# Edge weights products on two row halves of the array, and matmuls on zeros before a register load

## What was changed

The hidden features are laid out so that of two neighbouring tiles the first lies on partitions 0 to 48 and the second on 64 to 112 (`HALF` is 64); the weights matrix is loaded twice, onto the same two ranges. Each group's `hidden` is loaded by two transfers of four tiles each, where it was one of eight, and in pieces of 128 columns. In the second tensor pass, twelve matmuls on a matrix of zeros (112 columns each, into the part of bank 6 that holds no sums) stand in `scatter` after its waits and ahead of its register loads.

```diff
+BUSY = 12
+HALF = EP // 2
...
-        hidden = sb("hidden", [D48 + 1, 2, G * EP])
+        hidden = sb("hidden", [EP, 2, G * EP])
...
-        wfc2 = [sb(f"wfc2_{n}", [D48 + 1, W2]) for n in range(2)]
+        wfc2 = [sb(f"wfc2_{n}", [EP, W2]) for n in range(2)]
...
-            load(wfc2[0][:, :], fc0w2)
-            load(wfc2[1][:, :], fc1w2)
+            for v in range(2):
+                load(wfc2[0][HALF * v:HALF * v + D48 + 1, :], fc0w2)
+                load(wfc2[1][HALF * v:HALF * v + D48 + 1, :], fc1w2)
...
-                            sp.dma_start(hidden[0:D48, s, :], hidden_of[n * D48:(n + 1) * D48,
-                                                                       wide_group(2 * i + s)]).then_inc(q.hidden_in[s], 16)
+                            for v in range(2):
+                                sp.dma_start(
+                                    hidden[HALF * v:HALF * v + D48, s, 0:G // 2 * EP].rearrange("p (u e) -> p u e", e=EP),
+                                    hidden_of[n * D48:(n + 1) * D48, wide_group(2 * i + s)].rearrange(
+                                        "p (u v e) -> p u v e", v=2, e=EP)[:, :, v, :]).then_inc(q.hidden_in[s], 16)
...
+                    if name == "ten2":
+                        for _ in range(BUSY):
+                            M.matmul(bank(6)[:, HI * F:512], zb[:, 0:EP], zb[:, 0:512 - HI * F],
+                                     start=False, stop=False, skip_group_check=True)
...
-                    pe.wait_ge(q.hidden_in[s], earlier_dma[name] + 16 * i + 16)
+                    pe.wait_ge(q.hidden_in[s], 2 * earlier_dma[name] + 32 * i + 32)
...
-                            j = 2 * u + v
-                            last = M.matmul(bank(2 + 2 * (u % 2) + v)[:, 0:W2], hidden[:, s, j * EP:(j + 1) * EP],
-                                            wfc2[n][:, :], start=True, stop=True)
+                            rows = slice(HALF * v, HALF * v + D48 + 1)
+                            last = M.matmul(bank(2 + 2 * (u % 2) + v)[:, 0:W2], hidden[rows, s, u * EP:(u + 1) * EP],
+                                            wfc2[n][rows, :], start=True, stop=True)
```

More of the change, by code:

```diff
@@ L301, in gnn_kernel @@
         earlier_dma = {name: 16 * SSTEPS * (0 if name == "gcn2" else turn) for name, turn in turn_of.items()}
-        N_LOADS = 1 + 2 + len(brow) + 1 + 2 + KB * 5
+        N_LOADS = 1 + 2 + len(brow) + 1 + 4 + KB * 5
         EDGE_LOADS = ((src_i, src), (dst_i, dst), (w_in, eweight), (type_i, etype))
```

## What the kernel has to compute

```python
def _edge_weights(edge_attr, w1, b1, w2, b2):
    h = jax.nn.relu(edge_attr @ w1 + b1)
    return h @ w2 + b2
...
w = _edge_weights(edge_attr, fc0_w1, fc0_b1, fc0_w2, fc0_b2)      # (E, 320)
x = node_attr[dst]
msg_s = jnp.einsum('ei,eij->ej', x, wa) * inv
msg_v = jnp.einsum('ei,eij,ec->ejc', x, wb, sh1) * inv
out = _seg_mean(msg, src, N)
...
w = _edge_weights(edge_attr, fc1_w1, fc1_b1, fc1_w2, fc1_b2)      # (E, 320)
path_a = jnp.einsum('ei,eij->ej', s, wa)
path_b = jnp.einsum('eic,ec,eij->ej', v, sh1, wb) * float(1.0 / np.sqrt(3.0))
node1 = _seg_mean(msg, src, N)
```

## Baseline

| What | Before |
|---|---|
| Time, median of 3 runs | 8251.21 us (8246.0 to 8260.82) |
| Profiled execution's own time | 8250.27 us |
| Its span | 8248.5 us |
| TensorE matmul busy | 6446.3 us (78%) |
| VectorE busy | 5145.9 us (62%) |
| Weights products (L985), busy in both tensor passes | 1969.2 us in 3776 instructions |
| Weights products, first and last start | 4657.0 us and 7378.7 us |
| Share of the chain that ended last: TensorE, L985 | 68%, 23% |

### One profiled run, no edit

How to read it: one execution, slowest core, us unless ns; L and a number is a source line. 1 busy time by engine, 2 the same in 40 slices (tenths; PEclk the granted TensorE clock), 3 DMA queues, 4 the chain that set the end, 5 groups by cost and what they waited for, 6 DMA issues and landing times.

```text
span 8248.5 us, 159714 instructions
## 1 busy us (share of the span) xinstructions
PE 6446.3 (78%) x42178; PEld 4126.7 (50%) x42189; DVE 5145.9 (62%) x8797; ACT 3329.1 (40%) x8343; POOL 2598.5 (32%) x3632
## 2 busy tenths in 40 slices
PE   4444449997666667776777799999989999986776
PEld 1222224443444435554555566666656666655555
DVE  8666663335886765555555566666667777766555
ACT  0333333342111116665666433333333333335665
POOL 1777770001333331111111233333333333321111
PEclk8667665665555555555555555555556666656666
DMA  4111115564332211111111111111111111112221
GB/s 169 48 48 48 48 47 170 188 192 157 123 123 69 62 47 42 42 41 32 42 41 42 37 38 40 40 38 40 38 36 40 42 41 41 42 32 40 44 44 38
DMA packets 399512, 522.67 MB, mean 63 GB/s; under 512 B 169435, under 2 KB 169975, under 8 KB 399480
## 3 DMA queue, kind: packets, MB, share of 16 engines
q1 hardware_dynamic: 342264, 418.69, 18.2%
q10 hardware_dynamic: 32128, 77.83, 2.6%
q0 software_dynamic: 25088, 25.74, 0.9%
HBM read 356.50 MB, written 165.58 MB: 63 GB/s over the span
## 4 chain that ended last, share of the span: by engine, by line
PE 68%; issue 15%; POOL 9%; DVE 4%; DMA 2%; ACT 1%; DVEq 0%; SPq 0%; ACTq 0%; another core or an unknown queue 0%; POOLq 0%
PE ps L985 23%; PE ps L943 20%; PE ps L974 10%; POOL sorted_cells L494 9%; PE ps L871 4%; PE ps L937 3%; PE ps L969 2%; PE ps L863 2%; DVE prod L1516 1%; DMA cell<-sorted_cells 1%; PE ps L882 1%; PE ps L959 1%; PE ps L782 1%; PE ps L860 1%; DMA lo_rows<-lo_out 0%
## 5 line engine op out<-in xcount | busy, mean ns | idle before, releaser
L943 PE MATMUL ps<-parts,turned 128*128 x16992 | 1705.2, 269 | 386.6 <-issue 364.5
L609 ACT ACTIVATE od<-iota,lo_ring 128x128 bf16<-128x128 f32 x4720 | 1443.4, 388 | 1393.3 <-PE ps L964 412.5
L985 PE MATMUL ps<-wfc,hidden 49*128 49x320 f32 x3776 | 1969.2, 691 | 25.8 <-DVE prod L1516 25.7
L943 PEld LDWEIGHTS ps<-parts,turned 128*128 128x128 bf16 x16992 | 1395.7, 120 | 914.7 <-issue 708.3
L985 PEld LDWEIGHTS ps<-wfc,hidden 49*128 49x128 f32 x3776 | 1070.5, 297 | 565.5 <-issue 457.2
L531 POOL TENSOR_TENSOR rest<-message,pieces 128x128 f32<-128x128 f32 (+1 forms) x826 | 518.4, 628 | 2589.4 <-ACT pieces L684 2589.4
L1516 DVE TENSOR_TENSOR prod<-ps,chosen 128x640 f32<-128x640 f32 x944 | 776.6, 823 | 791.1 <-PE ps L985 786.5
L526 POOL TENSOR_TENSOR prod<-prod 128x640 f32<-128x640 f32 x472 | 689.3, 1460 | 1715.2 <-DVE prod L1516 1715.2
L974 PE MATMUL ps<-spr,od 128*128 128x240 bf16 x3776 | 822.1, 397 | 247.8 <-issue 193.4
L494 POOL DMA_INDIRECT sorted_cells<-cell,row_at x784 | 823.2, 1050 | 398.6 <-issue 246.8
L684 ACT CAST pieces<-message 128x128 bf16<-128x128 f32 (+1 forms) x826 | 249.6, 302 | 1430.3 <-DVE message L1442 608.2
(11 more groups left out here) (241 smaller groups left out, 6837.1 us busy)
## 6 DMA issues: line engine op xcount, KB each, us to landing
turned<-turned_src SPq DMA_DIRECT2D x472, 256.0 KB, 2.6
lo_wide<-lo_rows SPq DMA_DIRECT2D x236, 256.0 KB, 3.6
turned<-turned_dst SPq DMA_DIRECT2D x236, 256.0 KB, 2.9
hidden_all<-prod ACTq DMA_DIRECT2D x118, 384.0 KB, 4.1
hidden<-hidden_all SPq DMA_DIRECT2D x236, 192.0 KB, 3.0
sorted_cells<-blank ACTq DMA_DIRECT2D x2, 15104.0 KB, 68.5
cell<-sorted_cells SPq DMA_DIRECT2D x118, 256.0 KB, 4.1
turned_dst<-turned SPq DMA_DIRECT2D x118, 256.0 KB, 4.1
```

The source lines that it names most:

```text
L609: last = A.activation(to[:, j, :], iota[:, 0:EP], ACT.Abs, bias=lo(j), scale=-1.0)
L943: last = M.matmul(o, lhs, view[:, part, bass.ds(of[j] * width, width)], start=part == 0, stop=part == PARTS - 1)
L985: last = M.matmul(bank(2 + 2 * (u % 2) + v)[:, 0:W2], hidden[:, s, j * EP:(j + 1) * EP], wfc2[n][:, :], start=True, stop=True)
```

## Expected

TensorE was taken to bound both tensor passes, and afterwards a cycle of row load, gather and products; gains of 319 and 200 us, 519 together, less some for shorter load pieces, gave 7750 us, range 7600 to 7950.

## Timing with the edit

The kernel now needs 5.2% less time.

The kernel takes 7827.41 us after the change (median of four runs, 7816.91 to 7832.05) against 8253.53 us before on the same chip: a ratio of 0.9482, 95% interval 0.9466 to 0.9498. The profiled span falls by 418 us, from 8248.5 to 7830.2 us. The two tensor passes together get 431 us shorter; the stages ahead of them end 12 us later, as they do by up to 13 us in profiles where the change plays no part (the first weights product starts at 4657.0 us in the kernel before and at 4669.7 us in the same kernel with one load moved).

What follows compares the result with a forecast made beforehand.

Steps and rivals of the forecast that it cites:

- a gain from overlapping products of which a load takes part back: Tensor passes: neighbouring products overlap on different row halves; TensorE's first-pass group falls from 11.6 to about 8.2 us, not paid in full.
- TensorE's saving wouldn't be paid in full: Both passes: the next gather's row load is issued only when this group's products end, so load, gather and products form a cycle.
- The five steps for eight: Half a group's weights products: eight instructions take the time of five, 4.63 us becoming about 2.9 us at 1.2 GHz.
- 4.5 us from the end of the products to the gather: Row load in both passes: 0.26 and 0.65 us to issues, 2.9 us to landing, about 0.65 us for a second hidden issue.
- my 1.5 us: Gather in the first pass: its forecast share of the cycle of load, gather and half a group's products.
- 8.9 us a group was forecast: First pass: load 4.5, gather 1.5 and products 2.9 us form the cycle; gain 2.7 x 118 = 319 us.
- The little that I took off for loads in shorter pieces: Hidden loads: an unsized deduction from the 519 us gain because they come in shorter pieces.
- 9.4 us a group and a gain of 200 us: Second pass: load 4.5, gather 2.5 and products 2.4 us, above VectorE's 8.3 us; gain 1.7 x 118 = 200 us.
- they would run mostly in time that TensorE spends waiting for the load: Twelve matmuls on zeros, second pass: about 1 us on TensorE, mostly in time it would wait for the row load.
- That they may hold the clock up: Twelve matmuls on zeros, second pass: they may keep TensorE's clock up; no size given.
- The way to a slower end: Halves do not overlap: products stay at 4.63 us, zeros add 1 us to 118 groups, about 8370 us; chance of slower 0.09.

## Review

### Why the prediction was right, and where its sum was off

The prediction, 7750 us within 7600 to 7950, held the measured 7827.41 us. Its mechanism, a gain from overlapping products of which a load takes part back, stands on the traces; how the products overlap, and several sizes, were wrong.

**Main cause.** Neighbouring weights products run side by side on the two row halves. At the same granted clock of 0.50, the eight instructions of four products take 2.51 us where they took 4.63 us. With everything of the change kept, but both products on the same rows, the kernel took 8451.45 us instead of 7827.41 us, and its first tensor pass was as long as before the change (1388 us against 1387; 1066 us with the two halves). A higher clock is at most a small part of the first pass's gain of 321 us. The granted clock did rise there, from 0.50 to 0.61, but half a group's products took 2.24 us on average (eight of 1606 instructions in 449.5 us) against 2.51 at 0.50, and the gather 1.76 us (176.4 us for 100 groups) against 1.78 before. One such half stands in the cycle of a group, so 0.27 x 118 = 32 us is an estimate of what the clock gave. The lines are the groups of the kernel after from 4700 to 5600 us (count, busy, mean ns, idle before):

```profile
L995 PE MATMUL ps<-wfc,hidden 49*128 49x320 f32 x1606 | 449.5, 703 | 13.5 <-DVE prod L1526 12.1 <-issue 1.4
L949 PE MATMUL ps<-parts,turned 128*128 x2400 | 176.4, 252 | 195.0 <-DMA turned<-turned_dst 195.0
```

The Trainium skill, in "TensorEngine Tiling (Array Packing)", section "Theoretical Speedup", gives up to twice the speed where the contracted dimension is at most 64. The trace agrees in size: 4.63 to 2.51 us is 1.84 times for the burst, its end included.

**The rest of the gain was lost to the row load, as predicted.** I had said that TensorE's saving wouldn't be paid in full, since the next gather's rows are loaded only after these products end and behind the hidden loads on the same queue. That is what the chain shows, 9.30 us from gather to gather in the first pass, and moving that one load ahead of the hidden loads took another 429 us off (7398.21 us), with no changed instruction on any compute engine. The clock rose with it (0.61 to 0.78 and 0.67 to 0.89), and its share of the 429 us was not separated. The same move in the kernel before was worth 46 us (8208.05 us). The cost here is one of order: the row buffer is free when the gather has read it, but its load waits in the queue until the weights are made.

**The five steps for eight were wrong.** I took it that only the second instruction of one product could run beside the first of the next, and so 2.9 us for half a group. The weight loads come in twos, 0.53 us apart: four steps, 2.51 us.

**The load was sized too short.** I took 4.5 us from the end of the products to the gather. In the first pass's chain it is 1.37 + 2.83 + 0.71 = 4.9 us; I had left out the 0.71 us between landing and the gather's start. The gather, too, was longer than my 1.5 us: 1.76 us on average, and it had taken 1.78 us in that pass before the change. In the first pass these two errors and the products that I had counted too long cancel: 8.9 us a group was forecast and 8.9 us measured, 319 us of gain against 321. That close a hit is luck. The little that I took off for loads in shorter pieces no run shows: with the loads so, but both products on the same rows, the first pass took 1388 us against 1387.

**The second pass is the term that was mis-sized.** I forecast 9.4 us a group and a gain of 200 us; it takes 10.1 us and gains 110 us. I had let the clock shorten its gather to 2.5 us, but it stays at 2.9 us (284.9 us for 98 groups), and the step from the products' end to the gather, by what is left of the pace when half a group's products take 2.2 us on average, is 10.1 - 2.2 - 2.9 = 5.0 us, not 4.5.

**The zeros were of no use and cost nothing here.** I had said that they would run mostly in time that TensorE spends waiting for the load; so they do. Without them the second pass takes 1233 us instead of 1235, and the gather's wait for the load grows by 1.45 us a group. With them 60 of 98 gathers still wait for the load; in a chain without such a wait the zeros do stand on the path (1.23 us), but taking them away only lets the load set the same pace. That they may hold the clock up is not borne out: the granted clock of that pass was 0.70 without them and 0.67 with them. Where TensorE is full, as with both products on the same rows, they stand in the way: the second pass then takes 202 us more than before the change, 132 us of it in the zeros themselves.

**The way to a slower end** was that the halves do not overlap, at about 8370 us. With both products on the same rows the kernel took 8451.45 us; that sum had counted 1 us a group for the zeros, which took 1.12, and not the lower clock (0.59 against 0.63) at which products rose from 7.4 to 7.9 us a group and the gather from 2.94 to 3.08.

### What to carry to other kernels

When the engine that was full gets faster, look at which transfers were issued relative to its end: a load that was hidden behind it becomes the next limit, and the profile names it only afterwards, as a wait of that engine for a transfer. In an in-order queue, a load whose buffer is already free should not stand behind a wait for something later; here that order was worth as much (429 us) as the change itself (426 us), and only 46 us before the change had made TensorE's part short. Work put in to fill a wait is judged by removing it: if the time stays and the wait grows instead, it bought nothing.

### What was not expected of the hardware

- TensorE's granted clock did not follow its busy share. Before the change, in the first pass, it was busy in 595 of 600 us at 0.50, the low level of 1.2 GHz. After, busy in 77% of the pass, it was granted 0.61; with the row load moved ahead, busy in 83%, 0.78, and in the second pass, busy in 90%, 0.89. The Trainium skill, in "TensorE: Matmul & The Clock Gate", section "Part 1: The HAM clock gate", says that activity releases the throttle; this trace does not agree where activity is read as the profile's busy time. What else differs between these stretches was not separated.
- Twelve bf16 matmuls on zeros for each group of the second pass went with a lower clock there, not a higher one, in two pairs of kernels: 0.59 against 0.63 with TensorE full (both products on the same rows, against the kernel before) and 0.67 against 0.70 with it waiting (the kernel after, with and without them). That the zeros are the cause is not shown: the first pair differs in the hidden loads too, and the second pair differs by almost as much in the first pass, which has no zeros (0.61 and 0.63).
- The first pass, which the zeros don't touch, took 1050 us in the profile without them and 1066 us with them, and the stages ahead of it ended 16 us earlier. That is nearly all of the 34 us between the two profiled executions (the medians differ by 22 us), and no run here explains it.
